# Routed gate and up products with the weights stationary, and five experts' weights split beside the slot tiles

**Profile.** How to read it: one execution, slowest core, us unless ns; L and a number is a source line. 1 busy time by engine, 2 the same in 40 slices (tenths; PEclk the granted TensorE clock), 3 DMA queues, 4 the chain that set the end, 5 groups by cost and what they waited for, 6 DMA issues and landing times.

```text
span 852.1 us, 14415 instructions
## 1 busy us (share of the span) xinstructions
PE 783.6 (92%) x5344; PEld 611.9 (72%) x5345; DVE 529.0 (62%) x974; ACT 411.4 (48%) x552; POOL 116.4 (14%) x140
## 2 busy tenths in 40 slices
PE   4998999999998799979997889999999999998998
PEld 4998999899997366667764556676766667665666
DVE  6699999999998598793298653233333333323334
ACT  4889897888877654413434532222223222221221
POOL 0000000000000011122210011135311111017600
PEclk9999999999999899969999999999999999999999
DMA  9560102021111200406990013111111111102300
GB/s 360 171 196 31 62 31 63 32 64 38 55 62 44 60 1 28 196 25 174 279 218 2 1 46 109 37 32 43 32 43 32 38 37 33 36 20 78 90 27 23
DMA packets 25749, 62.81 MB, mean 74 GB/s; under 512 B 4556, under 2 KB 13024, under 8 KB 25584
## 3 DMA queue, kind: packets, MB, share of 16 engines
q1 hardware_dynamic: 15296, 42.50, 16.9%
q0 software_dynamic: 4224, 10.58, 4.4%
q10 hardware_dynamic: 6192, 9.24, 3.0%
HBM read 54.69 MB, written 7.61 MB: 73 GB/s over the span
## 4 chain that ended last, share of the span: by engine, by line
PE 52%; DVE 26%; ACT 13%; issue 6%; DMA 1%; POOL 1%; SPq 0%; DVEq 0%; POOLq 0%; ACTq 0%
PE ps L1672 16%; PE ps L1685 9%; PE ps L1560 7%; PE ps L1575 5%; DVE split L907 5%; ACT split L638 4%; PE ps L1391 4%; ACT feat L629 4%; PE ps L1679 3%; DVE feat L900 3%; PE ps L1507 3%; DVE ex L1241 3%; ACT feat L628 2%; DVE scratch L1087 2%; DVE feat L903 2%
## 5 line engine op out<-in xcount | busy, mean ns | idle before, releaser
L1672 PE MATMUL ps<-ex,sx_t 128*128 x600 | 142.6, 379 | 3.9 <-issue 1.7
L1408 PE MATMUL ps<-w,split 128*128 (+1 forms) x1536 | 130.3, 246 | 9.5 <-DVE split L907 9.5
L1408 PEld LDWEIGHTS ps<-w,split 128*128 128x128 f16 x1536 | 126.1, 98 | 14.4 <-issue 10.9
L1391 PE MATMUL ps<-w_tok_sb,feat 128*128 (+1 forms) x704 | 120.4, 332 | 13.0 <-ACT feat L629 12.7
L1391 PEld LDWEIGHTS ps<-w_tok_sb,feat 128*128 128x128 f32 x704 | 116.9, 194 | 12.8 <-issue 12.8
L1560 PE MATMUL ps<-x,sh 128*128 128x512 f16 (+2 forms) x600 | 117.1, 339 | 0.0
L1315 DVE TENSOR_SCALAR sx_t<-ps 128x256 f16<-128x256 f32 x40 | 17.0, 424 | 152.0 <-PE ps L1665 152.0
L1672 PEld LDWEIGHTS ps<-ex,sx_t 128*128 128x128 f16 x600 | 58.3, 98 | 62.3 <-issue 9.7
L844 ACT COPY hid_t<-ps 128x768 f32<-128x768 f32 x40 | 31.9, 798 | 126.2 <-PE ps L1679 126.2
L1575 PE MATMUL ps<-sh_dn,sh_h 128*128 128x192 f32 x384 | 73.5, 335 | 17.5 <-DVE sh_h L1248 16.7
L1685 PE MATMUL ps<-ex_dn_sb,hid_t 128*128 x480 | 84.7, 326 | 1.0 <-ACT hid_t L844 1.0
(11 more groups left out here) (213 smaller groups left out, 957.4 us busy)
## 6 DMA issues: line engine op xcount, KB each, us to landing
stage<-gu SPq DMA_DIRECT2D x36, 320.0 KB, 3.0
ex_raw<-gu SPq DMA_DIRECT2D x8, 768.0 KB, 22.7
ex_raw<-gu SPq DMA_DIRECT2D x16, 384.0 KB, 24.9
ex_dn_sb<-ex_dn SPq DMA_DIRECT2D x8, 576.0 KB, 8.1
x_sb<-x_t SPq DMA_DIRECT2D x8, 512.0 KB, 9.3
w_tok_sb<-w_tok ACTq DMA_DIRECT2D x1, 4032.0 KB, 17.4
slots_y<-sy ACTq DMA_DIRECT2D x40, 96.0 KB, 1.6
rows_x<-xn POOLq DMA_DIRECT2D x4, 512.0 KB, 7.2
```

Of the source, the lines that this page charges most:

```text
L1391: ins = mm(ps[:, j, 0:D], feat[slot_][:, which, j * P:(j + 1) * P], flat[:, bass.ds((3 * t + i) * 2 * D + which * D, D)], start=first and ...
L1408: ins = mm(ps[:, j, D:2 * D], split[i - 1][:, low, which, j * P:(j + 1) * P], weights(w_low, which), start=False, stop=last and which == 1 ...
L1672: ins = mm(ps[:, 3 * n + q, :], sx_t[n][:, x, k], ex16[:, bass.ds(e * SPLIT + at_, PIECE)], start=m == 0, stop=m == 4)
```

**Timings so far.**

- median of 3 runs: 854.52 us (854.19 to 855.9)
- the profiled execution: 853.87 us, span 852.1 us
- TensorE, VectorE, ScalarE busy: 92%, 62%, 48%
- 441 to 508 us (most of shared blocks 2 and 3 of 0 to 3): TensorE busy: 53.2 of 67 us
- 530 to 749 us (slot tiles): TensorE, VectorE, ScalarE busy: 216.3, 75.8, 59.6 of 219 us
- on VectorE for each slot tile: row columns, gated product, output copy: 0.42 + 0.42, 1.01, 0.36 us
- on ScalarE for each slot tile: SiLU, hidden columns: 0.90, 0.80 us

**Reference program.**

```python
x = hidden_states.reshape(T, H)                  # T = 4 * 513, H = 192
topk_w, topk_idx = ...                           # 2 of 8 experts for each token
g = einsum('th,eih->tei', x, routed_gate)        # I = 768
u = einsum('th,eih->tei', x, routed_up)
h = silu(g) * u
routed_all = einsum('tei,ehi->teh', h, routed_down)
routed_out = einsum('teh,te->th', routed_all, combine)
shared_out = (the same product with two shared experts) / 2
out = x_residual + shared_out + routed_out
```

**Change tried.** In the slot tiles the weights become the stationary operand of the gate and up products and the token columns the moving one: 60 matmuls of 128 columns instead of 15 of 512. The hidden values come out with their channels on the partitions, and the six transposes and ScalarE's copy of them are gone. Slot rows are transposed through bank 6 instead of the tile's own bank. Every expert owns at least one tile now, so tile j belongs to an expert of number j at most. Experts 0 to 2 are split in the shared blocks, experts 3 to 7 after tiles 1 to 5 on ScalarE and VectorE, and tiles wait for the splits that they may need. The first tiles are written out and no longer in the loops, and the load of the second shared expert's weights waits for the last split.

```diff
-        SPLITS = {(1, 5): 1, (2, 1): 1, (2, 2): 2, (2, 3): 1, (2, 4): 1, (2, 5): 2,
-                  (3, 0): 1, (3, 1): 2, (3, 2): 1, (3, 3): 2, (3, 4): 1, (3, 5): 1}
+        FIRST_SPLIT = 3
+        split_at = {at_: divmod(p, 2) for p, at_ in enumerate([(1, 5), (2, 2), (2, 4), (3, 0), (3, 3), (3, 5)])}
+        def split_beside(tile):
+            e = tile - 1 + FIRST_SPLIT
+            return [(e, 0), (e, 1)] if tile > 0 and e < NE else []
+        PEEL = (NE - FIRST_SPLIT + 2) // 2
...
             sp.wait_ge(s_ya, B + 2)
+            sp.wait_ge(s_exlow, 2 * NE)
             load_gate_up(sh_raw[1], 1, s_shw[1])
...
-                act.wait_ge(s_exlow, 2 * p[0] + p[1])
+                if e + part > 0:
+                    act.wait_ge(s_exlow, (3 * e + 2 * part) // 2)
...
-            hidden_columns(0, 0)
             silu(1, 1)
             store(0, 0)
+            for p in split_beside(1):
+                high_part(p)
+            for i in range(1, PEEL):
                 for n in range(2):
-                    hidden_columns(2 * i + n - 1, 1 - n)
                     silu(2 * i + n, n)
                     store(2 * i + n - 1, 1 - n)
+                    for p in split_beside(2 * i + n):
+                        high_part(p)
...
-                link(nc.vector.tensor_copy(tiles_f[:, 0], tiles_i[:]))
+                link(nc.vector.tensor_scalar(tiles_f[:, 0], tiles_i[:], 1.0, None, ALU.max))
...
+            for i in range(1, PEEL):
+                for n in range(2):
+                    slot_columns(2 * i + 2 + n, n)
+                    routed_hidden(2 * i + 1 + n, 1 - n)
+                    dve.wait_ge(s_rst[n], 16 * i)
+                    routed_out(2 * i + n, n)
+                    for p in split_beside(2 * i + 1 + n):
+                        low_part(p)
...
-            def gate_up(n, e, parts):
-                for q in parts:
-                    for m, (x, k, w) in enumerate(((0, 0, 0), (0, 0, 1), (1, 0, 0), (0, 1, 2), (1, 1, 2))):
-                        at_ = w * ROW + q * PIECE
-                        ins = mm(ps[:, 3 * n + q, :], sx_t[n][:, x, k], ex16[:, bass.ds(e * SPLIT + at_, PIECE)], start=m == 0, stop=m == 4)
+            def gate_up(n, e):
+                for q in range(ROW // P):
+                    for m, (x, k, w) in enumerate(((0, 0, 0), (1, 0, 0), (0, 0, 1), (0, 1, 2), (1, 1, 2))):
+                        at_ = w * ROW + q * P
+                        ins = mm(ps[:, 3 * n + q // 4, q % 4 * P:(q % 4 + 1) * P], ex16[:, bass.ds(e * SPLIT + at_, P)], sx_t[n][:, x, k],
+                                 start=m == 0, stop=m == 4)
+                ins.then_inc(s_rg, 1)
...
-            def hidden_transposes(j, n):
...
-                gate_up(n, e, [0])
-                hidden_transposes(j - 1, 1 - n)
-                gate_up(n, e, [1, 2]).then_inc(s_rg, 1)
+                gate_up(n, e)
...
-            pe.wait_ge(s_exlow, 2 * NE)
+            pe.wait_ge(s_exlow, 2)
...
+            for i in range(NE // 2):
+                e = [expert_of(2 * i + n) for n in range(3)]
+                for n in range(2):
+                    pe.wait_ge(s_exlow, 2 * min(2 * i + 2 + n, NE))
+                    routed(2 * i + 1 + n, 1 - n, e[n + 1], e[n], i + 2)
```

More of the change, by code:

```diff
@@ L253, in vit_tower @@
         assert o <= xn_at + NT * WIDE * 4
[L255 to L259, removed]
         o = experts_at
@@ L362, in vit_tower @@
         s_rh = sem("routed_hidden_ready")
-        s_ht = sem("routed_hidden_transposed")
-        s_hte = sem("routed_hidden_columns_ready")
         s_ry = sem("routed_out_ready")
@@ L426, in vit_tower @@
         CLASS_UNIT = B * FC
-        SPLITS = {(1, 5): 1, (2, 1): 1, (2, 2): 2, (2, 3): 1, (2, 4): 1, (2, 5): 2,
-                  (3, 0): 1, (3, 1): 2, (3, 2): 1, (3, 3): 2, (3, 4): 1, (3, 5): 1}
-        order_of = [at_ for at_, n in SPLITS.items() for _ in range(n)]
-        assert len(order_of) == 2 * NE
-        split_at = {at_: [divmod(p, 2) for p in range(2 * NE) if order_of[p] == at_] for at_ in SPLITS}
+        FIRST_SPLIT = 3
+        split_at = {at_: divmod(p, 2) for p, at_ in enumerate([(1, 5), (2, 2), (2, 4), (3, 0), (3, 3), (3, 5)])}
+        assert len(split_at) == 2 * FIRST_SPLIT
+        def split_beside(tile):
+            e = tile - 1 + FIRST_SPLIT
+            return [(e, 0), (e, 1)] if tile > 0 and e < NE else []
+        PEEL = (NE - FIRST_SPLIT + 2) // 2
         def unit(s, b, c):
@@ L810, in high_part @@
             def high_part(p):
-                act.wait_ge(s_exlow, 2 * p[0] + p[1])
                 e, part = p
+                if part == 0 and e % (NE // 2) == 0:
+                    act.wait_ge(s_exw[2 * e // NE], 16 * 3 * NE // 2)
+                if e + part > 0:
+                    act.wait_ge(s_exlow, (3 * e + 2 * part) // 2)
                 nc.scalar.activation(ex16[:, bass.ds(e * SPLIT + part * (2 * ROW), ROW)], raw_flat[:, bass.ds((2 * e + part) * ROW, ROW)], ACT.Copy,
@@ L829, in _ @@
                 for c in range(FC):
[L830 to L833, removed]
+                    if (b, c) in split_at:
+                        high_part(split_at[b, c])
                     silu_chunk(unit(0, b, c), c, sh_h)
@@ L840, in silu @@
                                      scale=gu_down[:]).then_inc(s_rs, 1)
-            def hidden_columns(j, n):
-                act.wait_ge(s_ht, j + 1)
-                nc.scalar.copy(hid_t[n][:], ps[:, 6:8, :].rearrange("p a n -> p (a n)")[:, 0:FF].rearrange("p (c n) -> p c n", c=FC)).then_inc(s_hte, 1)
             def store(j, n):
@@ L850, in _ @@
             silu(0, 0)
-            hidden_columns(0, 0)
             silu(1, 1)
             store(0, 0)
-            with act.Fori(1, SLOT_TILES // 2) as i:
+            for p in split_beside(1):
+                high_part(p)
+            for i in range(1, PEEL):
                 for n in range(2):
-                    hidden_columns(2 * i + n - 1, 1 - n)
                     silu(2 * i + n, n)
                     store(2 * i + n - 1, 1 - n)
-            hidden_columns(SLOT_TILES - 1, 1)
+                    for p in split_beside(2 * i + n):
+                        high_part(p)
+            with act.Fori(PEEL, SLOT_TILES // 2) as i:
+                for n in range(2):
+                    silu(2 * i + n, n)
+                    store(2 * i + n - 1, 1 - n)
             store(SLOT_TILES - 1, 1)
@@ L1238, in low_part @@
                 dve.wait_ge(s_exhigh, 2 * e + part + 1)
+                if e > 0 and part == 0:
+                    dve.wait_ge(s_exlow, (3 * e + 1) // 2)
                 rows = slice(part * TAIL, P)
@@ L1301, in _ @@
                 for c in range(FC):
-                    for p in split_at.get((b, c), ()):
-                        low_part(p)
+                    if (b, c) in split_at:
+                        low_part(split_at[b, c])
                     hidden_chunk(unit(0, b, c), c, sh_h)
@@ L1308, in _, with slot_columns @@
                         router_steps[b, c]()
-            def slot_columns(j, n):
+            def slot_columns(j, n, bank=6):
                 dve.wait_ge(s_xt, j + 1)
-                moved = ps[:, 3 * n, 0:2 * P].rearrange("p (k n) -> p k n", k=2)
+                moved = ps[:, bank, 0:2 * P].rearrange("p (k n) -> p k n", k=2)
                 nc.vector.tensor_scalar(sx_t[n][:, 0], moved, X_UP, None, ALU.mult).then_inc(s_xte, 1)
@@ L1328, in routed_out @@
                 nc.vector.tensor_copy(sy[:, n], ps[:, 7, 256:256 + D]).then_inc(s_rye, 1)
-            slot_columns(0, 0)
+            slot_columns(0, 0, 0)
             hidden_class(CLASS_UNIT, sh_h)
@@ L1333, in _ @@
             shared_out_class(0)
-            slot_columns(1, 1)
+            slot_columns(1, 1, 3)
             routed_hidden(0, 0)
@@ L1339, in _ @@
                 routed_out(n, n)
-            with dve.Fori(1, SLOT_TILES // 2 - 1) as i:
+                for p in split_beside(1 + n):
+                    low_part(p)
[6 more added lines that the diff above has]
+                    for p in split_beside(2 * i + 1 + n):
+                        low_part(p)
+            with dve.Fori(PEEL, SLOT_TILES // 2 - 1) as i:
                 for n in range(2):
@@ L1659, in expert_of, with slot_transposes, down @@
                 return pe.value_load(expert_i[0:1, bass.ds(j, 1)], min_val=0, max_val=NE - 1)
-            def slot_transposes(n, loads):
+            def slot_transposes(n, loads, bank=6):
                 pe.wait_ge(s_sxe[n], 16 * loads)
                 for k in range(2):
-                    ins = nc.tensor.transpose(ps[:, 3 * n, k * P:(k + 1) * P], sx[:, n, k * P:(k + 1) * P], ident[:])
+                    ins = nc.tensor.transpose(ps[:, bank, k * P:(k + 1) * P], sx[:, n, k * P:(k + 1) * P], ident[:])
                 ins.then_inc(s_xt, 1)
-            def gate_up(n, e, parts):
-                for q in parts:
-                    for m, (x, k, w) in enumerate(((0, 0, 0), (0, 0, 1), (1, 0, 0), (0, 1, 2), (1, 1, 2))):
```

(24 more changed lines are left out.)

**Outcome.** Slower: a run takes 2.5% more time than it did.

The changed kernel takes 876.44 us (median of 4 runs, 876.3 to 877.52), against 855.21 us of the kernel before in the same runs: a ratio of 1.0249, 95% interval 1.0228 to 1.0269. It is slower by 21 us. The profiled execution has a span of 874.5 us.

What follows compares the result with a forecast made beforehand. TensorE was taken to bound the slot tiles, ScalarE and VectorE the shared blocks where the splits stand. Terms: 854.5 - 15 (slot tiles) - 12.5 (shared blocks) + 9 (splits beside tiles 1 to 5) = 836 us, range 823 to 850.

Steps and rivals of the forecast that it cites:

- The slot tiles: Gate and up products with stationary weights, transposes gone: 0.37 us saved on each of 40 tiles, 15 us in all.
- the price of a narrow matmul: Slot tiles: a 128-column matmul with its own weight load costs 54 to 62 ns, so 60 cost 3.25 to 3.7 us.
- The rival that was named: Slot tiles: weight loads exposed at about 25 ns each, some 0.8 us more a tile, near 883 us; slower had chance 0.09.
- The shared blocks: Blocks before the slot tiles: ten of sixteen split halves leave, routing steps stay, 12.5 us saved.
- The splits beside tiles 1 to 5: Splits on VectorE and ScalarE in a row make a tile 8 us against 5.8, returning about 9 us.

**Why the prediction was wrong.**

The forecast was 836 us, faster by 18.5; measured were 876.4, slower by 21.

**The main cause: TensorE is held back by its own address arithmetic.** With the weights stationary, a slot tile needs 36 register instructions for the addresses of its gate and up weights where it needed 9. TensorE's sequencer issues them in line with the matmuls: in the trace after, the 36 of a tile stretch over 4.45 us, while 60 matmuls at fixed addresses take 3.35 us. So the matmuls come about 78 ns apart instead of 56 wherever the sequencer is not ahead of them, and the sequencer comes late to the next pair as well. Taking the gate and up weights from fixed addresses, with the same 60 matmuls and 60 weight loads, brought the kernel from 876.4 to 830.1 us and a pair of tiles from 14.28 to 11.66: 1.64 us of that lie in the matmuls, and 0.88 in the idle time in front of the pair. Keeping the address in a register but needing only 3 of them for a tile gave 833.1 us.

**The slot tiles, forecast 15 us faster.** This is the step that failed. The forecast took the price of a narrow matmul, 54 to 62 ns, from rows whose addresses are almost all fixed when the program is built (96 register instructions for 1536 matmuls in one, none for 34 in the other), and carried it over to a stream where 36 of 60 matmuls follow a new address. It had no term for issuing these addresses. The array behaved as forecast: 55.8 ns a matmul with fixed addresses, and with these the products save 846.7 - 830.1 = 16.6 us over the old ones in the same schedule. The issue did not: in the real kernel the new products cost 29.7 us over the old ones in that schedule. The price of an address can be estimated from this case. Sixty matmuls of 4 columns at fixed addresses take 1.48 us in the chain of waits after, so the issue of 60 pairs of weight load and matmul needs no more than that:

```profile
485.57 1.48 PE ps L1572 x60
```

In the tile that follows idle time, 60 matmuls take 4.73 us; (4.73 - 1.48) / 36 is about 90 ns for one register instruction, an estimate. The trace records 46 ns for one, but the weight load behind it starts 95 ns after it. Before, 9 of them hid behind 15 matmuls of 216 ns.

**Why one tile of a pair is faster than the other.** The tile that follows "issue" idle time runs slow from its first matmul (4.73 us); the one right behind a down product starts at 57 ns a matmul and slows to 78 ns after 2.4 us (3.78 us in all). Its issue gets ahead while the 12 slow down matmuls run (1.95 us, 163 ns each) and then has its lead used up: in the trace the first register instruction of that tile starts 0.72 us before its first weight load, and in the slow tile 95 ns before it. The slow tile has no lead because the sequencer closes the loop and reads three expert numbers in front of it, for 2.7 us. The kernel before spends as long on that, but there the sequencer begins it 2.68 us before the array runs out of matmuls, and the idle time is 0.15 us; in the changed kernel it begins 1.58 us before, and the idle time is 1.31 us. The Trainium skill, "TensorE: Matmul & The Clock Gate", section "Architectural detail: the array is 16× 32×32, not 1× 128×128", gives TensorE a queue of 64, out of which weight loads are pulled ahead of matmuls; the trace agrees that there is a lead and that it ends, but doesn't show the queue's length.

**The rival that was named, weight loads exposed at 25 ns each, 883 us.** The forecast gave no row for the 25 ns; the nearest in the trace before are 60 matmuls of 4 columns with their loads in 1.48 us, 24.7 ns each. The rival's time was nearly right and its cause was not: 54 + 25 ns looks like the 78 ns that the trace shows, and the runs with fixed or fewer addresses rule it out, since the same 60 loads are hidden there. The Trainium skill has a rule that goes the same way: "TensorE: Matmul & The Clock Gate", section "Back-to-back issue gap", gives about 81 ns for a sustained stream of weight loads and matmuls of 128 columns. Here such a stream ran at 55.8 ns with fixed addresses; the two differ, and the measurement decides.

**The shared blocks, forecast 12.5 us faster.** The first tile started 17.3 us earlier, but most of it not for the reason given. The forecast counted ten halves that leave. The diff also loosened the wait between high and low parts, and that alone, in the kernel before, started the tiles 12.5 us earlier and took it from 853.9 to 842.7 us. What had bound these blocks was not the sum of split work but two engines waiting for each other: ScalarE waited 23.3 us for VectorE there, and 4.9 us with the wait loosened and all sixteen halves in place. The clock was a part of it: before, the granted clock was 0.95 from 441 to 508 us, for it fell to its lower level (1.2 GHz) right behind the stalls of 4.58 and 3.19 us, where the next eight matmuls took 2.22 and 2.84 us against 1.46 elsewhere; with the loosened wait alone it was 1.00 there.

**The splits beside tiles 1 to 5, forecast 8 us a tile.** Measured 7.8 us, so this length held for the tiles that it names. The sum had 9 us for them, though 2.2 us more on each of five tiles make 11. The cost is smaller than either in the changed kernel, about 3 us, because the tiles would have taken 7.14 us each anyway. With all halves back in the shared blocks the changed kernel took 877.1 us in one run, so moving them was worth nothing that one run can tell.

**Some luck in the parts that came out.** With fixed addresses the kernel took 830.1 us, inside the forecast range of 823 to 850. The products then saved what was forecast, 16.6 us for 15. That the schedule of the splits, with the products of before, gained 6.5 us where 12.5 less 9 was forecast was luck: most of that gain is the loosened wait's, which the forecast did not count.

**What to carry to other kernels.**

Count what each engine's sequencer must issue, not only what the array must do. An operand whose address depends on a run-time value can cost an instruction for every distinct address, and cutting a matmul into four narrow ones multiplies those while it shrinks the time that hides them. And where two engines hand work back and forth, look at what a wait needs to protect before moving work away: the looser wait alone made this kernel 11 us faster, the whole change made it 21 us slower.

**What the runs showed of the hardware.**

A stream of float16 matmuls of 128 columns, each with its own 128x128 weight load, ran at 55.8 ns a matmul at a granted clock of 1.00, so the loads were hidden almost wholly; an address in a register did not slow the load itself (3.35 us for 60 in either case). One register instruction for an address cost about 90 ns of issue, an estimate from the rows above, though its record is 46 ns long. On the page it appears only as "issue" idle time, as matmuls that lie further apart, and in the number of instructions; the view of the source line lists it, as FUSED_REGOPS of TensorE's sequencer. Reading an expert's number into a register, a TENSOR_LOAD of 304 ns, is such work too: it was hidden in the kernel before and stood open in the changed one.
